# Denominators inverted once and spread through DRAM, low halves of q and k made earlier

**Profiler page.** How to read it: one execution, slowest core, us unless ns; L and a number is a source line. 1 busy time by engine, 2 the same in 40 slices (tenths; PEclk the granted TensorE clock), 3 DMA queues, 4 the chain that set the end, 5 groups by cost and what they waited for, 6 DMA issues and landing times.

```text
span 1496.2 us, 33691 instructions
## 1 busy us (share of the span) xinstructions
PE 1350.4 (90%) x11704; PEld 1278.7 (85%) x11704; DVE 960.1 (64%) x1773; ACT 763.1 (51%) x1445; POOL 426.4 (28%) x646
## 2 busy tenths in 40 slices
PE   5577999999999999999999999999999999999897
PEld 5467888898888898888898888889888888988887
DVE  4545666766667766666776666677666667666562
ACT  4244445655544664544565544566554456555443
POOL 1213233322233322223332223332222333222220
PEclk8576999999999999999999999999999999999999
DMA  8534555543455543455553345554345555434510
GB/s 210 72 59 60 75 86 71 77 67 61 63 82 70 84 68 61 62 76 79 75 75 62 59 70 84 70 81 72 63 61 73 84 70 77 66 61 61 73 22 15
DMA packets 120146, 106.95 MB, mean 71 GB/s; under 512 B 14000, under 2 KB 107056, under 8 KB 120112
## 3 DMA queue, kind: packets, MB, share of 16 engines
q1 hardware_dynamic: 120112, 106.50, 48.3%
HBM read 22.56 MB, written 8.39 MB: 21 GB/s over the span
## 4 chain that ended last, share of the span: by engine, by line
PE 63%; DMA 18%; SPq 6%; DVE 5%; issue 4%; ACT 3%; DVEq 0%; ACTq 0%
PE rows L362 20%; DMA KD<-k_lo 14%; PE wide_b L335 12%; PE wide_a L335 12%; PE score L384 9%; PE summed L397 5%; PE turn L342 4%; SPq L309 3%; DMA QD<-q_lo 3%; DVE q_lo L833 2%; ACT hidden_f L615 1%; ACT AT_hi L621 1%; SPq L291 1%; DMA X<-in_x 1%; SPq L304 1%
## 5 line engine op out<-in xcount | busy, mean ns | idle before, releaser
L725 DVE TENSOR_TENSOR A<-score,mask 128x512 f32<-128x512 f32 x256 | 167.7, 686 | 249.5 <-PE score L384 249.5
L384 PE MATMUL score<-QD,KD 48*128 48x128 f32 x1024 | 144.4, 412 | 104.9 <-DMA KD<-k_lo 81.7
L384 PEld LDWEIGHTS score<-QD,KD 48*128 48x128 f32 x1024 | 122.6, 305 | 131.2 <-issue 128.6
L735 DVE TENSOR_TENSOR hidden_l<-hidden_f,hidden_h 128x512 fp32r<-128x512 f32 x256 | 185.8, 745 | 50.7 <-ACT hidden_h L556 50.0
L362 PE MATMUL rows<-w_h,hidden_h 128*128 128x256 f32 x512 | 173.9, 340 | 1.0 <-DVE hidden_l L735 1.0
L556 ACT ACTIVATE hidden_h<-hidden_f 128x512 fp32r<-128x512 f32 x256 | 161.5, 631 | 7.2
L551 ACT ACTIVATE z2t_h<-turn 128x512 fp32r<-128x512 f32 x32 | 19.1, 597 | 280.6 <-PE turn L342 280.6
L362 PE MATMUL rows<-w_h,hidden_l 128*128 128x256 f32 x512 | 162.1, 317 | 0.0
L362 PE MATMUL rows<-w_l,hidden_h 128*128 128x256 f32 x512 | 161.6, 316 | 0.0
L362 PE MATMUL rows<-wproj_h,hidden_h 128*128 128x256 f32 x512 | 145.0, 283 | 0.0
L362 PE MATMUL rows<-wproj_l,hidden_h 128*128 128x256 f32 x512 | 144.9, 283 | 0.0
(11 more groups left out here) (128 smaller groups left out, 4172.7 us busy)
## 6 DMA issues: line engine op xcount, KB each, us to landing
QD<-q_hi SPq DMA_DIRECT2D x128, 128.0 KB, 4.9
KD<-k_hi SPq DMA_DIRECT2D x128, 128.0 KB, 6.7
X<-in_x SPq DMA_DIRECT2D x32, 256.0 KB, 2.6
VD<-VN SPq DMA_DIRECT2D x64, 128.0 KB, 3.7
QD<-q_lo SPq DMA_DIRECT2D x64, 128.0 KB, 7.3
KD<-k_lo SPq DMA_DIRECT2D x64, 128.0 KB, 7.9
XC<-in_x SPq DMA_DIRECT2D x64, 128.0 KB
DD<-ND SPq DMA_DIRECT2D x128, 64.0 KB, 2.4
```

What stands on the lines that cost most here:

```text
L384: mm = pe.matmul(score[g][:, P * c:P * c + P], KD[64 * g:64 * g + 3 * D, ch:H * P:NCH], QD[64 * g:64 * g + 3 * D, ch:H * P:NCH], start=Tru ...
L725: dve.tensor_tensor(A[:, n % 4, :].rearrange("p (c r) -> p c r", c=4), score[n % 2][:, :].rearrange("p (c r) -> p c r", c=4), mask4, ALU.m ...
L735: dve.tensor_tensor(HB[1][:, 2 * n:2 * n + 2, :].rearrange("p k t -> p (k t)"), HF[:, n % 2, :], HB[0][:, 2 * n:2 * n + 2, :].rearrange("p ...
```

**Timings so far.**

| what | value |
| --- | --- |
| time, median of 3 runs | 1493.48 us (1491.93 to 1496.65) |
| span of the profiled execution | 1496.2 us |
| TensorE busy, its granted clock | 90%, 0.9 or more of full in most of the span |
| VectorE, ScalarE, GpSimd busy | 64%, 51%, 28% |
| chain that ended last | TensorE 63%; DMA 18%, of which KD<-k_lo 14%; SyncE's issuing 6%; VectorE 5% |
| start of `scores(0)` in two consecutive turns (chain) | 743.13 and 787.98 us: one turn is 44.85 us |
| TensorE waiting for KD<-k_lo at the scores (200 to 1400 us) | 74.0 us in 26 waits, 2.8 each |
| reciprocal DD<-DD, 128x256, two in a turn | 64 of 1742 ns, 111.4 us in all |
| landing of a copy after its issue, median | DD<-ND 2.4 us, X<-in_x 2.6, QD<-q_hi 4.9, KD<-k_hi 6.7, QD<-q_lo 7.3, KD<-k_lo 7.9 |

**Reference program.**

```python
q = jax.nn.elu(q) + 1.0
k = jax.nn.elu(k) + 1.0
kv = jnp.einsum('bhnd,bhne->bnde', k, v)
qkv = jnp.einsum('bhnd,bnde->bhne', q, kv)
k_sum = k.sum(axis=1)
qk = jnp.einsum('bhnd,bnd->bhn', q, k_sum)
attn = qkv / qk[..., None]
...
attn = attn @ o_w.T + o_b
x = x + attn
xn2 = layer_norm(x, ln2_w, ln2_b)
h = jax.nn.gelu(xn2 @ fc_w.T + fc_b, approximate=False)
x = x + (h @ proj_w.T + proj_b)
...
h = jax.nn.relu(jnp.einsum('bsh,hi->bsi', hidden_states, W1) + b1)
return jnp.einsum('bsi,ih->bsh', h, W2) + b2
```

**Modification.** The four copies of the denominators now take one partition of each group of 32, and not 16, and place them in 32 partitions of a small tile DC. One reciprocal of 32x128 makes DI from it, where there were two of 128x256. SyncE stores DI to a tensor in DRAM (`den_rows`), and later loads it from there into DD, repeated 16 times over the partitions. The store is issued behind the copies of v and ahead of the high halves of q and k; the load behind the high halves and ahead of the low ones. In VectorE's order both `elu` and the low halves of q and k (`QKL`) come ahead of the AT products, which wait for the load; before, `QKL` stood behind AT_lo.

```diff
--- before.py
+++ after.py
@@ -137,6 +137,9 @@
         ND = sb("ND", [P, H, 8, 8])
         NN = sb("NN", [P, 4, 2, 64])
         DD = sb("DD", [P, 4, 2, 64])
+        DC = sb("DC", [4 * CH, 2 * 64])
+        DI = sb("DI", [4 * CH, 2 * 64])
+        den_rows = nc.dram_tensor("den_rows", (CH, 4 * 2 * 64), F32, kind="Internal").ap()
         AT = early[:, 3, :].rearrange("p (g m t) -> p g m t", g=TA, m=KC)
         ATH = sb("AT_hi", [P, TA, KC, P], F32R)
         ATL = sb("AT_lo", [P, TA, KC, P], F32R)
@@ -189,7 +192,7 @@
         a_used = [sem("a_used_0"), sem("a_used_1")]
         nd_ready = sem("nd_ready")
         num_moved, den_moved = sem("num_moved"), sem("den_moved")
-        den_inverted = sem("den_inverted")
+        den_packed, den_inverted, den_kept = sem("den_packed"), sem("den_inverted"), sem("den_kept")
         at_made = sem("at_made")
         at_hi, at_lo = sem("at_hi"), sem("at_lo")
         y_ready, yb_ready = sem("y_ready"), sem("yb_ready")
@@ -286,16 +289,21 @@
                 if live(c):
 
                     after(sp, (nd_ready, c, 2, 2), (at_made, c - 1, 2, 2), own=True)
-                    for dst, part, moved in ((DD, D, den_moved), (NN, 0, num_moved)):
-                        for j in range(4):
-                            sp.dma_start(dst[:, j, :, :].rearrange("p m t -> p (m t)"),
-                                         ND[32 * j + part:32 * j + part + D, :, :, :].rearrange("p h s i -> p (h s i)"))\
-                              .then_inc(moved, 16)
+                    for j in range(4):
+                        sp.dma_start(DC[j:4 * CH:4, :],
+                                     ND[32 * j + D:32 * j + D + 1, :, :, :].rearrange("p h s i -> p (h s i)")).then_inc(den_packed, 16)
+                    for j in range(4):
+                        sp.dma_start(NN[:, j, :, :].rearrange("p m t -> p (m t)"),
+                                     ND[32 * j:32 * j + D, :, :, :].rearrange("p h s i -> p (h s i)")).then_inc(num_moved, 16)
                 if live(q):
                     after(sp, (v_act, q, 1, 1), (v_turned, q - 1, 1, 1), own=True)
                     for g in range(TA):
                         sp.dma_start(VD[D * g:D * g + D, :], VN[:, g, :]).then_inc(v_moved, 16)
 
+                if live(c):
+                    after(sp, (den_inverted, c, 1, 1), (den_moved, c - 1, 16, 16), own=True)
+                    sp.dma_start(den_rows.rearrange("k (j t) -> (k j) t", j=4), DI[:, :]).then_inc(den_kept, 16)
+                if live(q):
                     after(sp, (scored[0], q - 1, 4, 4), (scored[1], q - 1, 4, 4), own=True)
                     for t, (dst, his, moved) in enumerate(((QD, (0, 2), q_moved), (KD, (0, 1), k_moved))):
                         after(sp, (qk_hi, q, t + 1, 2), own=True)
@@ -303,6 +311,11 @@
                             for h in his:
                                 sp.dma_start(dst[64 * g + D * h:64 * g + D * h + D, :].bitcast(F32),
                                              QKH[t][:, g, :].bitcast(F32)).then_inc(moved, 16)
+                if live(c):
+                    after(sp, (den_kept, c, 16, 16), own=True)
+                    sp.dma_start(DD[:, :, :, :].rearrange("p j m t -> p (j m t)"),
+                                 bass.AP(den_rows.tensor, 0, [[0, D], [4 * 2 * 64, CH], [1, 4 * 2 * 64]])).then_inc(den_moved, 16)
+                if live(q):
                     for t, (dst, lo, moved) in enumerate(((QD, 1, q_moved), (KD, 2, k_moved))):
                         after(sp, (qk_lo, q, t + 1, 2), own=True)
                         for g in range(TA):
@@ -541,7 +554,7 @@
 
                 def sums(u):
 
-                    moved = [(num_moved, b - 1, 64, 64), (den_moved, b - 1, 64, 64)] if u == 0 else []
+                    moved = [(num_moved, b - 1, 64, 64), (den_packed, b - 1, 64, 64)] if u == 0 else []
                     after(act, (a_used[0], b, 2 * u + 2, 4), (a_used[1], b, 2 * u + 2, 4), *moved)
                     act.activation(ND[:, :, :, 4 * u:4 * u + 4].rearrange("p h s i -> p i h s"),
                                    summed[u][:, :].rearrange("p (i h s) -> p i h s", i=4, h=H), ACT.Copy).then_inc(nd_ready, 1)
@@ -796,22 +809,24 @@
                 if live(a):
                     statistics("x", X, a, x_loaded, 16)
 
-                def invert(g):
-
-                    after(dve, (den_moved, b, 64, 64))
-                    dve.reciprocal(DD[:, 2 * g:2 * g + 2, :, :].rearrange("p j m t -> p (j m t)"),
-                                   DD[:, 2 * g:2 * g + 2, :, :].rearrange("p j m t -> p (j m t)")).then_inc(den_inverted, 1)
-
+                def invert():
+
+                    after(dve, (den_packed, b, 64, 64), (den_kept, b - 1, 16, 16))
+                    dve.reciprocal(DI[:, :], DC[:, :]).then_inc(den_inverted, 1)
+
+                if live(b):
+                    invert()
                 if live(q):
                     elu(0)
+                    elu(1)
+                    for t, moved in enumerate((q_moved, k_moved)):
+                        after(dve, (qk_hi, q, t + 1, 2), (moved, q - 1, 96, 96))
+                        dve.tensor_tensor(QKL[t][:, :, :].rearrange("p g n -> p (g n)"), EXPRELU[:, t, :],
+                                          QKH[t][:, :, :].rearrange("p g n -> p (g n)").bitcast(F32),
+                                          ALU.subtract).then_inc(qk_lo, 1)
                 if live(b):
-                    invert(0)
-                if live(q):
-                    elu(1)
-                if live(b):
-                    invert(1)
                     for g in range(TA):
-                        after(dve, (num_moved, b, 64, 64), (den_inverted, b, g + 1, 2), (at_hi, b - 1, 1, 1),
+                        after(dve, (num_moved, b, 64, 64), (den_moved, b, 16, 16), (at_hi, b - 1, 1, 1),
                               (at_lo, b - 1, 1, 1))
                         dve.tensor_tensor(AT[:, g, :, :].rearrange("p m (j t) -> p j m t", j=2), NN[:, 2 * g:2 * g + 2, :, :],
                                           DD[:, 2 * g:2 * g + 2, :, :], ALU.mult).then_inc(at_made, 1)
@@ -827,12 +842,6 @@
                     after(dve, (at_hi, b, 1, 1), (o_ready, b - 1, 1, 1))
                     dve.tensor_tensor(ATL[:].rearrange("p g m t -> p (g m t)"), AT[:].rearrange("p g m t -> p (g m t)"),
                                       ATH[:].rearrange("p g m t -> p (g m t)").bitcast(F32), ALU.subtract).then_inc(at_lo, 1)
-                if live(q):
-                    for t, moved in enumerate((q_moved, k_moved)):
-                        after(dve, (qk_hi, q, t + 1, 2), (moved, q - 1, 96, 96))
-                        dve.tensor_tensor(QKL[t][:, :, :].rearrange("p g n -> p (g n)"), EXPRELU[:, t, :],
-                                          QKH[t][:, :, :].rearrange("p g n -> p (g n)").bitcast(F32),
-                                          ALU.subtract).then_inc(qk_lo, 1)
                 if live(f):
                     hidden_lo(f, 0, g_hi, g_lo)
                     hidden_lo(f, 1, g_hi, g_lo)

```

**Effect.** The kernel now needs 16.8% more time.

The changed kernel takes 1746.21 us (median of 4 runs, 1744.64 to 1747.85) against 1492.76 us before: a ratio of 1.1681, 95% interval 1.1649 to 1.1713, or 253 us more. The forecast of 1670 us had the direction and the cause, but the time lies 6 us above its range (1560 to 1740).

What follows compares the result with a forecast made beforehand. The prediction took the full DMA engines' backlog to bound the turn: the late DD load moves AT about 11 us back, less 2.3 us for q_lo and k_lo; 5.7 us over some 31 turns, 177 us, gives 1670 us, between 1560 and 1740.

Steps and rivals of the forecast that it cites:

- The low halves' gain was hollow: Last q and k copies: k_lo tile about 5 us earlier gains nothing; 1.5 MB need 12.7 us at 124 GB/s.
- The load's place in the backlog: Load of DD, issued behind eight high copies near 732.5 us, lands 6.7 us later, near 739.5; a quiet one takes 2.6.
- The strongest way to the other side: Load of DD overtakes the backlog, landing in 2.6 us; scores perhaps 1 us sooner, about 1465 us; faster given 0.04.
- The shift of the AT products: AT, made at 728.4 us before, moves about 11 us back and takes VectorE's later work along.
- from AT to the scores: VectorE's work behind AT: last hidden low half at 747.6 us, scores at about 748.5 to 749, against 743.1.
- a little: TensorE idles longer, at the output projection first, so a little clock may go too; no size given.
- The sum: Whole loop: scores later by 5.7 us for each of some 31 turns, 177 us.
- A cost the forecast counted as a gain: Early copies: without the denominators' 240 KB, scores may start 1 us sooner if the load lands early.

**Why the time ended above the forecast.**

**The main cause.** The kernel became slower by 253 us because the division now waits for a load of 256 KB from DRAM that SyncE issues behind eight copies of 128 KB, in the one stretch of the turn in which the DMA engines are full. The load lands 6.9 us after its issue, the AT products begin 39.6 us after the scores of their turn and not 29.3, and TensorE stands still for 10.7 us a turn ahead of the output projection. With the same store and load, but no division and nobody waiting for the load, the kernel took 1548.5 us: 198 of the 253 us are this wait. With the load moved ahead of the eight copies it took 1568.4 us, 178 us less.

**The low halves' gain was hollow: right, the reason shown in part.** The forecast said that an earlier issue of the last copies gains nothing, as the DMA engines work off a backlog of 1.5 MB at 124 GB/s. With the low halves early alone, the time was 1495.8 against 1496.6 us, and the copies ended 16.0 us after their first issue, before 15.8. But there the low halves, though ready 3.8 us sooner, were not issued sooner, as SyncE was busy with the high ones; so the backlog was not tested by itself. That it matters was seen where the low copies were issued 9 us later, behind the stretch of full engines: they landed in 4.3 us and not 8.4.

**The load's place in the backlog: right.** The load was forecast to land about 7 us after an issue near the end of the high halves; it did so in 6.9 us. In the last turn, where no q or k is copied any more, the same load landed in 3.2 us. The strongest way to the other side, a load that overtakes the backlog, didn't come about.

**The shift of the AT products: right, 10.3 and not 11 us.** They went from 29.3 to 39.6 us after the scores. The landing took what was forecast; the rest of the difference is that the front of the turn ran somewhat earlier. SyncE issues the denominators 19.3 us after the scores (835.46 - 816.13) and not 20.9 (720.04 - 699.10), but of these 1.6 us only 0.6 are left at the first high half (27.4 against 28.0 us), since the store and its wait now stand ahead of it. One source of the earlier front is probably the clock: before, TensorE's pause was directly ahead of the scores, and the work behind it ran partly at a granted clock of 0.50 (the 1.2 GHz level); now the pause is ahead of the output projection, and the work behind the scores is at full clock.

**The term that was mis-sized: from AT to the scores.** The forecast carried VectorE's order along: last hidden low half at 738.9, plus 11, less the 2.3 us of q_lo and k_lo, so that the scores would follow the start of AT by 9.3 us (739.5 to 748.8). Measured are 12.2 us (855.76 to 867.93). VectorE wasn't what set this stretch. AT_lo is done 2.6 us after AT began, and from 858.46, 0.1 us later, TensorE is busy without a break up to the scores: output projection, last W1 block, turning v, first half of W2. Before, it did this row of work from 732.29 to 740.3 us, 8.0 us at full clock and while the k copies were still under way, so it cost nothing. Behind the late AT_lo it needs 9.5 us, as the clock behind the long pause is at 0.50 for the first 3 us. The windows of the changed kernel (stretch: us, busy time of PE, PEld, DVE, ACT, POOL with counts, granted clock, DMA share, GB/s):

```profile
847.30:858.40 11.10, 0.58 (x5) 0.38 (x4) 2.64 (x7) 1.85 (x4) 0.49 (x1) 0.69 1.11 130
858.40:861.40 3.00, 2.94 (x14) 2.97 (x15) 1.55 (x2) 2.10 (x5) 3.00 (x4) 0.50 0.00 0
858.46:867.93 9.47, 9.47 (x66) 9.16 (x66) 6.66 (x17) 4.14 (x8) 7.44 (x9) 0.83 0.00 0
```

The twelve matmuls of the output projection take 2.90 us here, at 0.50 of the clock, where they took 1.44 (732.29 to 733.73), as the timeline of the kernel before shows (its first matmul, the first behind it, the last of the row of work):

```profile
732.29 0.28 PE L362 MATMUL rows<-wo_h,AT_hi 128*128 128x256 f32 x1
...
733.73 0.28 PE L335 MATMUL wide_a<-z3t_h,w_h 128*128 128x256 f32 x1
...
739.99 0.28 PE L362 MATMUL rows<-w_l,hidden_h 128*128 128x256 f32 x1
743.13 1.15 PE L384 MATMUL score<-QD,KD 48*128 48x128 f32 x8 [2.86 <-DMA KD<-k_lo]
```

The 2.7 us up to the start of TensorE and its 9.5 us give the 12.2. At full clock it would have been 2.7 + 8.0 = 10.7: so 1.4 of the missing 2.9 us is TensorE's work, which the forecast left to VectorE's order, and 1.5 is the clock, of which it said "a little" and gave no number. In three other kernels with this load, one with the low halves late, one with the load ahead of the high halves and one with ScalarE issuing it, the distance was 12.5, 13.1 and 12.3 us: the turn is as long as the time at which AT begins, plus 12 to 13.

**The sum.** The forecast had 5.7 us a turn over 31 turns, 177 us. This turn grew from 44.03 to 51.80 us, by 7.8: the 5.7, plus 2.9 from AT to the scores, less 0.8 of shift. Over the whole run the mean turn, from the first tile's AT to the last one's, went from 44.1 us (67.1 to 1434.4 us in 31 turns) to 51.7 us (78.6 to 1682.1): 7.6 us, or 236 us in all. The first tile's AT comes 11 us later as well, a cost that the forecast left out. Together that is the 247 us by which the profiled run is longer.

**A cost the forecast counted as a gain.** For the case that the load lands early, it said that 240 KB less among the early copies could start the scores 1 us sooner. With nobody waiting for the load, the high halves started 1.3 us later, 0.7 of it between the copies of v and q, where the store and its wait stand in SyncE's order; and with the load among them the copies took 0.4 us longer. That is 1.7 us a turn, and accounts for the remaining 53 us (1548.5 against 1495.5 us, ratio 1.0358).

**What to carry to other kernels.**

What a trip through DRAM costs depends first on what its load stands behind: with the same bytes, the time was 1746 us with the load behind eight copies and 1568 us ahead of them. Find the stretch in which the DMA engines are full, and keep anything that an engine waits for out of it. The trip isn't free elsewhere either: it cost 53 us with nobody waiting for it, and no run here had a load of fewer bytes. A step that has slack only because another wait ends later is not off the path for a delay larger than that slack; here it was some 3 us, and the row of work between the step and the next wait, counted on the engine that does it, is what the delay adds to. Making the source of a copy earlier gains nothing while the queue that issues it is busy and the copies ahead of it keep the engines full.

**What the runs showed of the hardware that was not expected.**

- The same 256 KB load landed in 3.2 us with no copies of q and k about, in 4.0 us when issued just ahead of them, in 5.8 us when ScalarE issued it in their midst, and in 6.9 to 7.0 us when SyncE issued it behind them. The second issuing engine did not get past the backlog in that one run. The Trainium skill, "DMA: Bandwidth & Descriptors", section "Queues, rings and completion order", says that the queues of SyncE and ScalarE are rings on the same 16 DMA engines, which take turns between them packet by packet. The trace fits this: the load landed 1.1 us sooner after its issue, and the copies KD<-k_hi, which it now shared the engines with, went from 6.1 to 7.4 us. That the turns go packet by packet, no run here shows.
- TensorE's drop in clock moved with the pause. Before, it came behind a pause of 2.9 us at the scores, and 743.0 to 748.0 us ran at 0.50; in the changed kernel it comes behind a pause of 10.7 us at the output projection, and the stretch from 858.4 to 861.4 us runs at 0.50. The twelve matmuls after the first scores took 2.86 us before (behind the scores at 743.13; 1.93 a turn earlier) and take 1.63 now.
